# Attention and router layer on one core: TensorE's order inside a head's slot, score and value banks, and the spread of the tile finish

### Which function is being tuned?

```python
def attention(x, W_Q, W_K, W_V, W_O):            # x [4, 256, 256], 16 heads of 128
    q = einsum('bsd,hed->bhse', x, W_Q); k = ...W_K; v = ...W_V
    scores = einsum('bhse,bhme->bhsm', q, k) / sqrt(128)
    pattern = softmax(where(causal, -1e9, scores))
    z = einsum('bhsm,bhme->bhse', pattern, v)
    return einsum('bhse,hde->bsd', z, W_O)

def router(flat, router_weight, router_bias, expert_bias):   # 64 experts, top 8
    scores = softmax(flat @ router_weight.T + router_bias)
    topk_w, topk_idx = top_k(scores, 8)
    return flat * sum(topk_w) + einsum('tk,tkh->th', topk_w, expert_bias[topk_idx])

x = x + layernorm(attention(layernorm(x), ...))
x = x + layernorm(router(layernorm(x), ...))
```

### Which lines change?

TensorE's slot becomes: scores of U+1, output product of U-3, half of a value projection, value sums of U-2, query and key projection of U+3. Queries and keys have two PSUM banks and four buffers; values have one bank in place of two, so the first half of a pair's value projection waits for the low part of the pair before it. VectorE's and ScalarE's slots are reordered. The low part of the probabilities goes from VectorE to GpSimd from unit 12 on. Token tiles 2 to 7 are normalised and turned at other slots, most of them later. A tile's finish is spread over 13 slots in place of 7, and for the tiles before the last two it starts at other slots.

```diff
+        X_TURN_AT = {8: 2, 10: 3, 20: 4, 21: 5, 36: 6, 37: 7}
+        X_MOMENTS_AT = {U - 2: i for U, i in X_TURN_AT.items()}
+        FINISH_FROM = {19: 0, 25: 1, 35: 2, 41: 3, 51: 4, 53: 5}
+        SLOTS = UNITS + 6
...
-        qk_ps = pb("qk_ps")
-        v_ps = [pb("v_ps0"), pb("v_ps1")]
+        qk_ps = [pb("qk_ps0"), pb("qk_ps1")]
+        v_ps = pb("v_ps")
... GpSimd
+            def probs_low(n):
+                if exists(n) and n >= POOL_LOW_FROM and n != UNITS - 1:
+                    pool.wait_ge(probs_high_done, n + 1)
+                    nc.gpsimd.tensor_tensor(p_split[:, n % TURNS, 1, :], probs[:, n % TURNS, :],
+                                            p_split[:, n % TURNS, 0, :], ALU.subtract).then_inc(probs_low_by_pool, 1)
+            for U in range(1, SLOTS):
+                weights_high(U)
+                probs_low(U)
+                scale_probs(U + 1)
+                vo_low(U)
... ScalarE
+            for U in range(1, SLOTS):
                 probs_high(U)
...
                 exponentials(U + 1)
-                queries_keys_high(U + 2)
+                z_high(U - 2)
+                queries_keys_high(U + 3)
                 if U % 2:
                     values_high(U // 2 + 1)
                 vo_high(U + 5)
... VectorE
-            for U in range(1, UNITS):
+            for U in range(1, SLOTS):
                 negate_scores(U + 1)
-                z_low(U - 2)
-                probs_low(U)
-                if U % 2 == 0:
-                    values_low(U // 2)
-                ...
-                invert_sums(U + 1)
-                queries_keys_low(U + 2)
-                later_weights_low(U + 4)
+                queries_keys_low(U + 2)
+                probs_low(U)
+                later_weights_low(U + 4)
+                if U % 2 == 0 and U // 2 < PAIRS:
+                    values_low(U // 2)
+                ...
+                invert_sums(U + 1)
+                z_low(U - 2)
... TensorE
             def project_v(G, a):
-                    if a == 0 and G > 1:
-                        pe.wait_ge(v_split, G - 1)
+                    if a == 0 and G > 0:
+                        pe.wait_ge(v_split, G)
...
             for U in range(1, UNITS):
                 scores(U + 1)
-                project_qk(U + 2)
-                attend(U - 2)
+                attend(U - 3)
                 project_v(U // 2 + 1, U % 2)
...
-                values(U - 1)
+                values(U - 2)
+                project_qk(U + 3)
             turn_last_probs()
+            attend(UNITS - 3)
+            values(UNITS - 2)
             attend(UNITS - 2)
             values(UNITS - 1)
```

More of the change, by code:

```diff
@@ L43 @@
 TURNS = 4
+QK_TURNS = 4
+POOL_LOW_FROM = 12
 WCOLS = 3 * D + D
@@ L140, in layer_kernel @@
         o_ps = [pb("o_ps0"), pb("o_ps1")]
-        aux_ps = [pb("aux_ps"), v_ps[1]]
-        aux_of_lane = [aux_ps[0], s_ps, aux_ps[1]]
+        aux_ps = pb("aux_ps")
+        token_bank = [aux_ps, v_ps] + [aux_ps] * (TILES - 2)
+        aux_of = [aux_ps] * 5 + [o_ps[0], s_ps, qk_ps[0]]
+        last_turned = qk_ps[1]
         x_loaded = [sem(f"x_loaded{b}") for b in range(B)]
@@ L160, in layer_kernel @@
         probs_scaled = sem("probs_scaled")
+        probs_low_by_pool = sem("probs_low_by_pool")
         mid_ready = sem("mid_ready")
@@ L225, in exists, with lane_of @@
             return 0 <= n < UNITS
-        def qk_bank(n):
-            return z_ps if n == 1 else qk_ps
         def attention_of(e):
             return o_ps[e // 2 % 2][:, (e % 2) * D:(e % 2 + 1) * D]
-        X_TILE_AT = {2 * i - 3: i for i in range(2, TILES)}
-        FINISH_FROM = {b * HEADS + HEADS + 2 + a * 7: 2 * b + a for b in range(B - 1) for a in range(2)}
+        X_TURN_AT = {8: 2, 10: 3, 20: 4, 21: 5, 36: 6, 37: 7}
+        X_MOMENTS_AT = {U - 2: i for U, i in X_TURN_AT.items()}
+        FINISH_FROM = {19: 0, 25: 1, 35: 2, 41: 3, 51: 4, 53: 5}
+        SLOTS = UNITS + 6
+        def lane_of(e):
+            return (0, 1, 0, 1, 0, 1, 2, 0)[e]
         def finishing(U):
[L243 to L246, removed]
+            return [(e, U - first) for first, e in FINISH_FROM.items() if 0 <= U - first < 13]
         def stats(who, lane, src):
@@ L308, in _ @@
                     sp.wait_ge(z_summed, U - TURNS + 1)
-                sp.wait_ge(probs_split, U + 1)
+                if U < POOL_LOW_FROM:
+                    sp.wait_ge(probs_low_done, U + 1)
+                else:
+                    sp.wait_ge(probs_low_by_pool, U + 1 - POOL_LOW_FROM)
                 sp.dma_start_transpose(pT[:, U % TURNS, :, :],
@@ L314, in _ @@
                     load_weights(STAGE + 2 + U)
[L315 to L318, removed]
+                for e, at in finishing(U):
+                    if at == 12:
+                        store(e)
+            for e in range(TILES - 4, TILES):
                 store(e)
@@ L344, in _, with finish @@
                 nc.gpsimd.memset(chosen[lane][:, :], 0.0).then_inc(chosen_cleared, 1)
-            def finish(lane, e, step):
+            def finish(e, step):
+                lane = lane_of(e)
                 if step == "attn rstd":
@@ L374, in finish @@
                                             ALU.add).then_inc(out_ready, 1)
-            STEPS = {0: ("attn rstd", "residual"), 1: ("mid rstd",), 5: ("mix eps",), 6: ("mix rstd", "output")}
+            STEPS = {0: ("attn rstd",), 1: ("residual",), 2: ("mid rstd",), 6: ("mix eps",), 10: ("mix rstd", "output")}
             def weights_high(U):
@@ L407, in _ @@
             weights_high(-1)
[L408 to L414, removed]
-                vo_low(U)
[L416 to L428, removed]
+            scale_probs(1)
+            weights_high(0)
+            vo_low(0)
+            for U in range(1, SLOTS):
+                weights_high(U)
+                probs_low(U)
+                scale_probs(U + 1)
+                vo_low(U)
+                if U in X_MOMENTS_AT:
+                    token_rstd(X_MOMENTS_AT[U])
+                for e, at in finishing(U):
+                    for step in STEPS.get(at, ()):
+                        finish(e, step)
+            for step in ("attn rstd", "mid rstd", "mix eps", "mix rstd"):
+                for e in (TILES - 2, TILES - 1):
+                    finish(e, step)
         @block.scalar
@@ L440, in tokens_high, with finish @@
                 nc.scalar.activation(xT_hi[:, :, i * P:(i + 1) * P],
-                                     aux_ps[i == 1][:, 0:D].rearrange("p (c n) -> p c n", c=KD),
+                                     token_bank[i][:, 0:D].rearrange("p (c n) -> p c n", c=KD),
                                      ACT.Copy).then_inc(x_hi_done, 1)
-            def finish(lane, e, step):
+            def finish(e, step):
+                lane = lane_of(e)
                 if step == "copy mid":
@@ L533, in _ @@
             vo_high(5)
-            for U in range(1, UNITS):
[L535 to L540, removed]
+            queries_keys_high(3)
+            for U in range(1, SLOTS):
+                if U == UNITS:
                     last_probs_high()
                 probs_high(U)
-                exponentials(U + 1)
-                queries_keys_high(U + 2)
[L545 to L548, removed]
+                for e, at in finishing(U):
+                    if at in STEPS:
+                        finish(e, STEPS[at])
+                if U - 1 in X_TURN_AT:
+                    tokens_high(X_TURN_AT[U - 1])
+                exponentials(U + 1)
+                z_high(U - 2)
+                queries_keys_high(U + 3)
                 if U % 2:
@@ L551, in _ @@
                 vo_high(U + 5)
-            z_high(UNITS - 1)
             for step in ("copy mid", "exponentials", "copy chosen"):
-                for lane in (1, 2):
-                    finish(lane, TILES - 3 + lane, step)
+                for e in (TILES - 2, TILES - 1):
+                    finish(e, step)
         @block.vector
@@ L576, in tokens_low, with finish @@
                 nc.vector.scalar_tensor_tensor(out=xT_lo[:, :, i * P:(i + 1) * P],
-                                               in0=aux_ps[i == 1][:, 0:D].rearrange("p (c n) -> p c n", c=KD),
+                                               in0=token_bank[i][:, 0:D].rearrange("p (c n) -> p c n", c=KD),
                                                scalar=1.0, in1=xT_hi[:, :, i * P:(i + 1) * P],
                                                op0=ALU.mult, op1=ALU.subtract).then_inc(x_split, 1)
-            def finish(lane, e, step):
+            def finish(e, step):
+                lane = lane_of(e)
                 if step == "attn stats":
@@ L702, in probs_low @@
             def probs_low(n):
-                if exists(n) and n != UNITS - 1:
+                if exists(n) and n < POOL_LOW_FROM:
                     dve.wait_ge(probs_high_done, n + 1)
-                    nc.vector.tensor_tensor(p_split[:, n % TURNS, 1, :], probs[:, n % 2, :],
```

(147 more changed lines are left out.)

77 lines of the change are left out of this document (40 added, 37 removed).

### What did one profiled run look like?

One profiled execution on the slowest core, in us unless ns is written; L12 is line 12 of the kernel. 1 busy time (PEld: TensorE's weight loads), 2 busy tenths in 40 slices (PEclk: granted clock), 3 DMA queues, 4 the chain that ended last, 5 costly groups with the idle time before them and its releaser, 6 DMA issues.

```text
span 290.3 us, 6882 instructions
## 1 busy us (share of the span) xinstructions
PE 263.0 (91%) x2455; PEld 225.5 (78%) x2455; DVE 222.3 (77%) x734; ACT 185.6 (64%) x541; POOL 131.9 (45%) x271
## 2 busy tenths in 40 slices
PE   7959988898999999899998999899998999898672
PEld 7738777787997888789887888789887988796551
DVE  4898988898776777677777877777777777777475
ACT  3876787775765677577675766676675676566220
POOL 5399999973113322632253322632344314631162
PEclk9999999999999999999999999999999999999995
DMA  6997762221225221253213362135221342332101
GB/s 248 398 300 238 142 181 43 54 56 28 56 54 58 56 52 34 54 66 63 56 38 47 72 58 54 30 72 58 56 55 34 68 56 54 49 66 47 25 18 36
DMA packets 55361, 23.47 MB, mean 81 GB/s; under 512 B 51040, under 2 KB 53280, under 8 KB 55328
## 3 DMA queue, kind: packets, MB, share of 16 engines
q1 hardware_dynamic: 55328, 23.05, 36.9%
HBM read 9.60 MB, written 1.05 MB: 37 GB/s over the span
## 4 chain that ended last, share of the span: by engine, by line
PE 54%; POOL 21%; DVE 17%; ACT 3%; issue 3%; POOLq 0%; DVEq 0%; ACTq 0%
PE qk_ps L875 16%; PE o_ps L934 10%; PE v_ps L892 9%; PE s_ps L860 4%; PE z_ps L910 4%; POOL w_lo L402 3%; POOL probs L395 3%; POOL w_hi L386 3%; PE s_ps L857 3%; POOL w_raw L384 3%; DVE qk_lo L719 2%; POOL probs L393 2%; PE z_ps L913 2%; DVE z_lo L687 2%; PE z_ps L944 2%
## 5 line engine op out<-in xcount | busy, mean ns | idle before, releaser
L393 POOL TENSOR_SCALAR probs<-probs,inv_sum 128x128 f32<-128x128 f32 x63 | 24.5, 389 | 114.6 <-DVE inv_sum L727 114.5
L875 PE MATMUL qk_ps<-xT_hi,w_hi 128*128 128x256 f16 x252 | 61.9, 273 | 0.0
L875 PE MATMUL qk_ps<-xT_lo,w_hi 128*128 128x256 f16 x252 | 61.9, 273 | 0.0
L719 DVE SCALAR_TENSOR_TENSOR qk_lo<-qk_ps,qk_hi 128x512 f16<-128x512 f32 x63 | 43.2, 686 | 10.6 <-ACT qk_hi L495 9.3
L875 PE MATMUL qk_ps<-xT_hi,w_lo 128*128 128x256 f16 x252 | 48.1, 273 | 0.0
L462 ACT ACTIVATE z_hi<-z_ps 128x256 f16<-128x256 f32 x64 | 24.6, 384 | 33.4 <-PE z_ps L913 31.9
L486 ACT ACTIVATE probs<-neg_scores,neg_max 128x128 f32<-128x128 f32 x64 | 25.6, 400 | 29.0 <-DVE neg_max L680 28.4
L934 PE MATMUL o_ps<-w_hi,z_hi 128*128 128x256 f16 x128 | 35.1, 274 | 8.9 <-DVE z_lo L687 8.7
L678 DVE CUSTOM_DVE_ANT_0 neg_scores<-s_ps,mask 128x128 f32<-128x128 f32 x64 | 18.4, 287 | 29.3 <-PE s_ps L860 29.3
L705 DVE TENSOR_TENSOR p_split<-probs,p_split 128x384 f16<-128x384 f32 x63 | 37.2, 590 | 2.6 <-ACT p_split L471 2.5
L495 ACT ACTIVATE qk_hi<-qk_ps 128x512 f16<-128x512 f32 x63 | 36.3, 576 | 3.2 <-PE qk_ps L875 3.2
(11 more groups left out here) (152 smaller groups left out, 684.1 us busy)
## 6 DMA issues: line engine op xcount, KB each, us to landing
w_raw<-in_weights_dram SPq DMA_DIRECT2D x16, 512.0 KB, 5.8
out_dram<-out_sb SPq DMA_DIRECT2D x8, 128.0 KB, 2.0
pT<-p_split SPq DMA_TRANSPOSE x63, 2.7
x_sb<-in_x_dram SPq DMA_DIRECT2D x3, 256.0 KB, 8.4
x_sb<-in_x_dram SPq DMA_DIRECT2D x2, 128.0 KB, 2.2
rw_sb<-in_router_w_dram SPq DMA_DIRECT2D x1, 64.0 KB, 8.7
eb_sb<-in_expert_b_dram SPq DMA_DIRECT2D x1, 64.0 KB, 9.2
rb_sb<-in_router_b_dram SPq DMA_DIRECT2D x1, 32.0 KB, 8.5
```

The costliest lines, as they stand in the source:

```text
L393: nc.gpsimd.tensor_scalar(probs[:, s, 0:P], probs[:, s, 0:P], inv_sum[:, s, 0:1], P_SCALE, ALU.mult, ALU.mult)
L719: nc.vector.scalar_tensor_tensor(out=qk_lo[:, n % 2, :], in0=qk_bank(n)[:, :], scalar=QKV_DOWN, in1=qk_hi[:, n % 2, :], op0=ALU.mult, op1= ...
L875: last = nc.tensor.matmul(qk_bank(n)[:, part * SEQ:(part + 1) * SEQ], w[i][:, h, base + c * P:base + (c + 1) * P], xT[j][:, c, cols], star ...
```

### How fast was the old version?

| | |
|---|---|
| time, median of 3 runs | 293.2 us (292.95 to 293.35) |
| the profiled execution's own time | 292.1 us |
| its span in the profile | 290.3 us |
| mean granted TensorE clock | 0.989 |

### Did it help?

The edit cost 16.1% of the run time.

| | before | after |
|---|---|---|
| time, median | 293.27 us (292.95 to 294.58, 4 runs) | 341.23 us (338.16 to 342.72, 4 runs) |
| ratio, 95% interval | | 1.161 (1.151 to 1.171) |
| span of the profiled execution | 290.3 us | 340.8 us |
| mean granted TensorE clock, profiled execution | 0.989 | 0.951 |

What follows compares the result with a forecast made beforehand. TensorE was taken to bound the kernel after about 60 us, GpSimd's weight splitting before. Sum: 293.2 + 36 (new wait) + 4 (early slots) - 8 (recovered waits) - 2 (end) = 323 us, range 311 to 333 us.

Steps and rivals of the forecast that it cites:

- the +4 us for the early slots: Slots before unit 12: a longer stall, partly hidden in GpSimd's pace, less four token tiles' statistics leaving; balance +4 us.
- The new wait, once per even slot from unit 12 on: TensorE's value projection waits for the values' low part: stalls some 1.45 us in 25 even slots, units 12 to 60, +36 us.
- What the change should win back, 8 us: Deeper pipeline and spread finish remove most of the 8.7 us output products waited for z's low part: -8 us.
- The tail, 2 us faster: At the end, more products stand between the last scores and the last value sums: about -2 us.

### Why was the prediction wrong?

It forecast slower, by 30 us, for the right reason; it was 48 us, outside the range. The step that failed is the +4 us for the early slots; there the kernel lost 20.5 us. The main cause of the outcome is the value projection's new wait for the values' low part: the profile shows 47.9 us of it in 30 waits, all new. With the second values bank put back the kernel took 309.1 us, and with the bank left single but emptied at the end of the odd slot 300.97 us, against 341.2 us.

- **The new wait, once per even slot from unit 12 on (right, in mechanism and size).** The prediction added up VectorE's chain from the last scores to the values' low part, 2.2 us, and took off 0.77 us that TensorE could fill: 1.45 us per pair of units, 36 us for 25. Measured from slot 12 to slot 60: 2.21 us and 1.44 us, 25 times, 36 us.
- **The early slots (this step failed).** The prediction saw that there VectorE has a probabilities' low part and a weight split ahead of the values' low part, then let part of the stall hide in GpSimd's pace, counted the token tiles that leave, and put the balance at +4 us. Measured by position: unit 12 is reached 20.5 us later than before. The five waits in slots 2 to 10 are 15.8 us, about 3.2 us each and not 1.4: the values' low part there stands behind ScalarE's copy of the probabilities too. With the single bank emptied early only 2.2 of the 20.5 us were left. With TensorE kept busy in these waits, so that its clock stayed up, 12.0 us were left: 3.3 us lost before the first of the waits and 8.7 us from there to unit 12. So part of the stall did hide, some 7 of 15.8 us (an estimate, 15.8 - 8.7), and what was lost in spite of it was still over twice the +4. GpSimd no longer ran full as before: it now waits itself for inverted row sums (15.7 us from 15 to 60 us, no such wait before), and these stand behind the same operations in VectorE's program; with the bank emptied early that wait was 5.2 us.
- **The clock (missing from the prediction, 8.5 of the same 20.5 us).** The waits of 2.6 to 4.1 us early on were followed by stretches at half the clock (granted 0.50 from 30 to 34 us, 0.84 on average from 14 to 90 us, 1.00 before). With 24 idle transposes on TensorE in each of the slots 2, 4, ... 12 the clock there was 0.98, unit 12 came 8.5 us sooner and the kernel was 6 us faster (335.3 us).
- **What the change should win back, 8 us (about right under the stall, not real without it).** The prediction expected most of the output products' waits for z's low part to go. Before the last slots these were 6.1 us, and none is left there in the changed kernel. From unit 12 to 63 it lost 27.8 us where the new waits cost 36, so 8 us came back. But with the values' wait removed by the second bank, the same stretch was still 8.0 us slower than before, and 3.7 us slower with one bank emptied early: tiles and finish steps now wait more.
- **The tail, 2 us faster (wrong sign).** From the last unit's negation to the end it took 26.8 us against 24.6. The output product's waits there are 4.8 us against 2.6: one more head is drained after the loop, and the longest of these waits, 2.2 us, has no counterpart before. The clock has a part in it: behind that wait it was 0.83 from 315 to 325 us. With the second values bank put back the same wait stood there and the clock did not fall, and the tail took 25.7 us.

### What carries over to other kernels?

A buffer taken away is free only if whoever empties it does so before the slot that refills it: write down, for each bank, the last reader's place in its engine's order and the work that the writer has in front of the request, and subtract (here 2.2 us against 0.77 us in the new order, and short by only some 0.2 us in the old one). When such a wait appears in a stretch where three engines hand work around, price it from the longest chain of that stretch and not from the steady one, and ask whether the gap is long enough to bring the clock down (here waits of 2.6 to 4.1 us did in most cases, waits of 1.28 us never). The size of a wait in the profile is not what its removal gives: the 47.9 us of this one are the profile's, and taking this one away gave back 32 or 40 of 48 us, depending on how.

### What did the runs show of the hardware that was not expected?

After each of the five waits of 2.6 to 4.1 us in the changed kernel TensorE ran some of its next matmuls at half clock, though it was busy all the time (24 matmuls from 30 to 34 us, 41 in the next 4 us). The fall did not always stand right at the wait's end. The third of them ended at 53.24 us, with the clock at 1.00 up to 54 us:

```profile
50.00:54.00 4.00, 0.94 (x9) 0.70 (x8) 2.95 (x7) 1.95 (x7) 2.22 (x5) 1.00 0.67 170
54.00:58.00 4.00, 4.00 (x27) 2.99 (x26) 0.94 (x3) 1.31 (x3) 3.05 (x6) 0.57 0.05 10
```

The waits of 1.28 us, 25 times from 87.6 us on, never did it: every window from 86 to 315 us shows a granted clock of 1.00, at a busy share of TensorE of about 85%. Between the two the outcome differed from kernel to kernel. The wait of 2.9 us for a weight's low part that ends near 17.5 us went with such a stretch in the changed kernel (granted clock 0.83 from 15 to 25 us) and with none in the one with the second values bank put back (1.00). The wait of 2.2 us in the last slots did so too (0.83 from 315 to 325 us, against 1.00 from 280 to 295 us there).

On GpSimd the probabilities' low part (128x384) took 915 ns each, against 590 ns on VectorE before; at 51 units that is 46.7 us, and it is not the releaser of any of TensorE's waits.
